# A gated time-mix and expert block on 8 cores: splitting all of the first tile's down products, plain up products for the third tile

## What was changed

The first tile's third group of down products is split as the others are; its low part is made by ScalarE's negated copy and an accumulating transfer on GpSimd's queue. The weights and the bias are loaded in another order. The third tile's up products are plain float32, so the split form is left to the last tile alone, and the copies of the up weights come later in ScalarE's list. The last tile's quotient is done in halves. Four filler matmuls are added before the first normed transposes and two after them. The low part of the up bias moves from VectorE to GpSimd, and the lists of VectorE, ScalarE and GpSimd are reordered.

```diff
--- before.py
+++ after.py
@@ -21,8 +21,7 @@
 WD_COLS = NC * sum(GROUP)
 SLOT = P + 1
 KB = 64
-SPLIT_UP = 2
-PLAIN = NG - 1
+SPLIT_UP = 3
 EPS = 1e-5
 
 
@@ -79,7 +78,6 @@
         decay_row = sb("decay_row", [P, NC, 2, SLOT])
         recip = sb("recip", [P, 2, NC, P])
         normed = sb("normed", [P, C])
-        n_all = sb("n_all", [P, NC, P])
         n_hi = sb("n_hi", [P, NC, P], F32R)
         n_lo = sb("n_lo", [P, NC, P], F32R)
         act_h = sb("act_h", [P, NG, PER_G, BOT])
@@ -127,7 +125,7 @@
 
         HALVES, WHOLE = [(0, 2), (2, NC)], [(0, NC)]
         PARTS = [HALVES] + [WHOLE] * (NT - 1)
-        CUTS = [HALVES] * (NT - 1) + [WHOLE]
+        CUTS = [HALVES] * NT
 
         def count_to(of, t, part=-1):
 
@@ -150,7 +148,8 @@
         wd_in = [sem(f"wd_in{g}") for g in range(NG)]
         wu_in = [sem(f"wu_in{g}") for g in range(NG)]
         out_done = [sem(f"out_done{t}") for t in range(NT)]
-        wd_hi_done, wd_lo_done = sem("wd_hi_done"), sem("wd_lo_done")
+        wd_hi_done, wd_lo_done = [sem(f"wd_hi_done{g}") for g in range(NG)], sem("wd_lo_done")
+        wd_neg_done, wd_sum_done = sem("wd_neg_done"), sem("wd_sum_done")
         wu_hi_done, wu_neg_done = sem("wu_hi_done"), sem("wu_neg_done")
         wu_lo_done = [sem(f"wu_lo_done{g}") for g in range(NG)]
         bu_zero, bu_hi_done, bu_done = sem("bu_zero"), sem("bu_hi_done"), sem("bu_done")
@@ -170,7 +169,7 @@
         bn2_done, mv2_done, ve2_done = sem("bn2_done"), sem("mv2_done"), sem("ve2_done")
         rs2_done = sem("rs2_done")
         norm_done, normT_done = sem("norm_done"), sem("normT_done")
-        n_all_done, n_hi_done, n_lo_done = sem("n_all_done"), sem("n_hi_done"), sem("n_lo_done")
+        n_hi_done, n_lo_done = sem("n_hi_done"), sem("n_lo_done")
         down_done, gate_step, th_done = sem("down_done"), sem("gate_step"), sem("th_done")
         parts_step, combT_sb = sem("parts_step"), sem("combT_sb")
         gelu_done, scale_done, hT_done = sem("gelu_done"), sem("scale_done"), sem("hT_done")
@@ -204,13 +203,14 @@
             load_ctx(1)
             sp.dma_start(bd_raw[:, :], bias_down).then_inc(bd_in, 16)
             load_down(0)
+            sp.dma_start(bu_raw[:, :], bias_up).then_inc(bu_in, 16)
+            load_down(2)
             load_x(2)
             load_down(1)
-            load_down(2)
             load_ctx(2)
-            for g in range(NG):
-                load_up(g)
-            sp.dma_start(bu_raw[:, :], bias_up).then_inc(bu_in, 16)
+            load_up(0)
+            load_up(1)
+            load_up(2)
             load_x(3)
             load_ctx(3)
             for t in range(NT):
@@ -268,17 +268,6 @@
             def add_bias(g):
                 nc.tensor.matmul(down_ps[:, g, 0:GROUP[g]], pm[:, :], group_bias(g), start=False, stop=True) \
                     .then_inc(down_done, 1)
-
-            def down_plain(t, g):
-
-                acc = down_ps[:, g, 0:GROUP[g]]
-                pe.wait_ge(wd_in[g], 16)
-                pe.wait_ge(n_all_done, 1)
-                for c in range(NC):
-                    if c == NC // 2:
-                        transpose_h(t, 0)
-                    nc.tensor.matmul(acc, n_all[:, c, :], wd_at(wd_raw, g, c), start=(c == 0), stop=False)
-                add_bias(g)
 
             def down_high(t, g):
 
@@ -291,8 +280,8 @@
                     pe.wait_ge(x1_done, t + 1)
                 if g == 2:
                     pe.wait_ge(n_lo_done, t + 1)
-                if t < 2:
-                    pe.wait_ge(wd_hi_done, 2 * g + 2)
+                if t == 0:
+                    pe.wait_ge(wd_hi_done[g], 2)
                 for c in range(NC):
                     pe.wait_ge(n_hi_done, parts_to(t, c // 2 if len(PARTS[t]) > 1 else 0))
                     nc.tensor.matmul(acc, n_hi[:, c, :], wd_at(wd_hi, g, c), start=(c == 0), stop=False)
@@ -304,10 +293,12 @@
                 for c in range(NC):
                     nc.tensor.matmul(acc, n_lo[:, c, :], wd_at(wd_hi, g, c), start=False, stop=False)
                 for c in range(NC):
-                    if t >= 1 and g == NG - 1 and c == NC // 2:
+                    if g == NG - 1 and c == NC // 2:
                         transpose_h(t, 0)
-                    if t < 2:
+                    if t == 0 and g < NG - 1:
                         pe.wait_ge(wd_lo_done, NC * g + c + 1)
+                    elif t == 0 and c == 0:
+                        pe.wait_ge(wd_sum_done, 16)
                     nc.tensor.matmul(acc, n_hi[:, c, :], wd_at(wd_lo, g, c), start=False, stop=False)
                 if t == 0 and g == 0:
                     pe.wait_ge(bd_done, 32)
@@ -380,15 +371,17 @@
             transpose_first()
             keep_warm(26)
             transpose_y(0)
-            keep_warm(9)
+            keep_warm(13)
             transpose_normed(0)
+            keep_warm(2)
             down_high(0, 0)
             down_high(0, 1)
             down_low(0, 0)
             transpose_front(1, 0)
             transpose_front(1, 1)
             down_low(0, 1)
-            down_plain(0, 2)
+            down_high(0, 2)
+            down_low(0, 2)
             transpose_h(0, 1)
             for i in range(PER_G):
                 up_plain(0, i)
@@ -475,12 +468,6 @@
                     nc.scalar.activation(n_hi[:, a:b, :].rearrange("p c n -> p (c n)"),
                                          down_ps[:, 2, a * P:b * P], ACT.Copy).then_inc(n_hi_done, 1)
 
-            def norm_whole():
-
-                act.wait_ge(n_lo_done, 1)
-                nc.scalar.activation(n_all[:, :, :].rearrange("p c n -> p (c n)"), down_ps[:, 2, :],
-                                     ACT.Copy).then_inc(n_all_done, 1)
-
             def gelu(t, g):
                 j = NG * t + g
                 act.wait_ge(down_done, j + 1)
@@ -517,7 +504,11 @@
             def down_high(g, half):
                 act.wait_ge(wd_in[g], 16)
                 nc.scalar.activation(wd_pair(wd_hi, g, half), wd_pair(wd_raw, g, half),
-                                     ACT.Copy).then_inc(wd_hi_done, 1)
+                                     ACT.Copy).then_inc(wd_hi_done[g], 1)
+
+            def down_negate(g, half):
+                nc.scalar.activation(wd_pair(wd_lo, g, half), wd_pair(wd_raw, g, half),
+                                     ACT.Copy, scale=-1.0).then_inc(wd_neg_done, 1)
 
             def place_bias(k, half, ready):
                 act.wait_ge(ready, 1)
@@ -558,80 +549,81 @@
             act.wait_ge(bd_zero, 1)
             place_bias(0, bd_hi, bd_hi_done)
             place_bias(1, bd_lo, bd_lo_done)
+            act.wait_ge(bu_in, 16)
+            act.wait_ge(bu_zero, 1)
+            nc.scalar.activation(bu[0:KB, :], bu_raw[:, :], ACT.Copy).then_inc(bu_hi_done, 1)
+            down_high(2, 0)
+            down_negate(2, 0)
+            down_high(2, 1)
+            down_negate(2, 1)
             down_high(1, 0)
+            norm_hi(0)
             down_high(1, 1)
-            norm_hi(0)
             exp_k(1)
             nc.scalar.preload_act_table_set(GELU_TANH)
-            norm_whole()
             scan_copy(1, 0)
             scan_copy(1, 1)
-            up_high(0)
-            up_high(1)
             gelu(0, 0)
             gate_tanh(0)
             gelu(0, 1)
-            up_high(2)
             h_out(0, 0)
-            up_negate(0)
             gelu(0, 2)
             nc.scalar.preload_act_table_set(LN_EXP)
             h_out(0, 1)
             reciprocals(1, 0)
             reciprocals(1, 1)
-            act.wait_ge(bu_in, 16)
-            act.wait_ge(bu_zero, 1)
-            nc.scalar.activation(bu[0:KB, :], bu_raw[:, :], ACT.Copy).then_inc(bu_hi_done, 1)
             shares_copy(0)
             h_out(0, 2)
-            down_high(2, 0)
-            down_high(2, 1)
             exp_k(2)
             nc.scalar.preload_act_table_set(GELU_TANH)
             norm_hi(1)
-            up_high(3)
-            up_negate(1)
-            up_negate(2)
             gelu(1, 0)
             gate_tanh(1)
             scan_copy(2, 0)
             scan_copy(2, 1)
             gelu(1, 1)
-            up_high(4)
             h_out(1, 0)
-            up_high(5)
             gelu(1, 2)
             nc.scalar.preload_act_table_set(LN_EXP)
             h_out(1, 1)
             reciprocals(2, 0)
             reciprocals(2, 1)
-            up_negate(3)
+            up_high(0)
             shares_copy(1)
             h_out(1, 2)
             exp_k(3)
             nc.scalar.preload_act_table_set(GELU_TANH)
-            up_negate(4)
-            up_negate(5)
+            up_negate(0)
             norm_hi(2)
-            up_high(6)
-            up_high(7)
+            up_high(1)
+            up_negate(1)
+            up_high(2)
             gelu(2, 0)
             gate_tanh(2)
             scan_copy(3, 0)
             scan_copy(3, 1)
-            up_high(8)
+            up_negate(2)
             gelu(2, 1)
             h_out(2, 0)
-            for i in range(6, NH):
```

(63 more changed lines are left out.)

## What the kernel has to compute

```python
# x, ctx: (16, 256, 512); per sequence, causal over its 256 rows, per channel
k, v = layernorm(x), ctx
num_t = sum_{s<t} decay^(t-1-s) exp(k_s) v_s + exp(u + k_t) v_t     # WKV scan
den_t = the same with v = 1
x = x + tanh(g_xattn) * num / den
# experts: 8 routed (top 2 of the softmax of the gate) and one shared, bottleneck 128
n = layernorm(x)
rw, sel = top_k(softmax(n @ gate_w.T), 2);  rw = rw / rw.sum()
down = n @ wd[e].T + bd[e];   h = gelu(down) * combine[e]
out = sum_e (h @ wu[e].T) + combine @ bu + gelu(n @ ws_d.T + bs_d) @ ws_u.T + bs_u
x = x + tanh(g_ffn) * out
```

## Where the time went without the edit

| | |
|---|---|
| time, median of 3 runs | 107.65 us (107.18 to 108.02) |
| the profiled execution's own time | 107.94 us |
| its span on the slowest core (core 1) | 106.1 us |
| spans of the 8 cores | 103.8 to 106.1 us |
| busy: TensorE, VectorE, ScalarE, GpSimd | 87.2, 70.7, 58.0, 12.4 us |
| share of TensorE in the chain that ended last | 43% |
| share of VectorE, ScalarE | 25%, 12% |

### Its profile

The page is one execution under the profiler, slowest core; times in us unless marked ns, Lnnn a source line. Parts: engine busy times, 40 slices in busy tenths (PEclk is TensorE's granted clock), DMA queues, the critical chain, the costliest instruction groups (busy, mean ns, idle before and its releaser), DMA issues.

```text
span 106.1 us, 1352 instructions; the slowest of 8 cores (103.8 to 106.1 us)
## 1 busy us (share of the span) xinstructions
PE 87.2 (82%) x428; PEld 69.4 (65%) x428; DVE 70.7 (67%) x172; ACT 58.0 (55%) x115; POOL 12.4 (12%) x30
## 2 busy tenths in 40 slices
PE   0489998499979983899999769999607999999970
PEld 0469988399645430699944328998307689998840
DVE  5445999797699777949997755596775622725220
ACT  4488565482969966636699916557990020233200
POOL 3010101300020033032002060020300200100000
PEclk9999999959999999999999999999985589999999
DMA  2989999996000000029300009600292001100002
GB/s 51 185 231 298 342 317 368 339 314 216 6 0 0 3 0 0 0 99 222 80 0 0 0 0 215 180 0 0 46 213 43 0 3 40 59 0 0 0 0 99
DMA packets 3308, 10.53 MB, mean 99 GB/s; under 512 B 395, under 2 KB 550, under 8 KB 3302
## 3 DMA queue, kind: packets, MB, share of 16 engines
q1 hardware_dynamic: 2834, 8.09, 24.3%
q0 software_dynamic: 432, 2.36, 11.0%
q10 hardware_dynamic: 36, 0.01, 0.0%
HBM read 7.04 MB, written 1.05 MB: 76 GB/s over the span
## 4 chain that ended last, share of the span: by engine, by line
PE 43%; DVE 25%; ACT 12%; issue 9%; POOL 4%; DMA 3%; DVEq 0%; POOLq 0%; ACTq 0%
PE down_ps L298 7%; PE down_ps L305 6%; PE down_ps L311 5%; DVE nd L690 5%; PE up_ps L365 4%; PE up_ps L374 4%; PE up_ps L368 4%; DMA xs<-x 3%; PE front_ps L232 3%; DVE nd L699 3%; PE down_ps L265 3%; POOL rs L919 2%; DVE recip L711 2%; POOL rs L915 2%; DVE nd L709 2%
## 5 line engine op out<-in xcount | busy, mean ns | idle before, releaser
L352 PE MATMUL up_ps<-wu_raw,h_all 128*128 128x512 f32 x36 | 16.8, 592 | 0.0
L227 PE MATMUL up_ps<-sm 128*128 128x128 f32 x78 | 11.4, 313 | 4.1 <-DMA sm<-smalls 4.1
L227 PEld LDWEIGHTS up_ps<-sm 128*128 128x128 f32 x78 | 11.0, 228 | 4.1 <-DMA sm<-smalls 4.1
L492 ACT ACTIVATE act_h<-down_ps 128x384 f32<-128x384 f32 x12 | 5.9, 493 | 11.2 <-DVE lg L749 8.2
L298 PE MATMUL down_ps<-wd_hi,n_hi 128*128 128x384 f32 (+1 forms) x44 | 10.9, 379 | 0.6 <-ACT n_hi L475 0.6
L690 DVE TENSOR_TENSOR_SCAN nd<-decay_row,nd 128x516 f32<-128x516 f32 x8 | 9.8, 1227 | 1.8 <-ACT nd L456 1.7
L305 PE MATMUL down_ps<-wd_hi,n_lo 128*128 128x384 f32 (+1 forms) x44 | 10.3, 358 | 0.0
L311 PE MATMUL down_ps<-wd_lo,n_hi 128*128 128x384 f32 (+1 forms) x44 | 10.3, 344 | 0.0
L475 ACT ACTIVATE n_hi<-down_ps 128x512 fp32r<-128x512 f32 (+1 forms) x5 | 2.5, 511 | 13.6 <-PE down_ps L265 13.6
L298 PEld LDWEIGHTS down_ps<-wd_hi,n_hi 128*128 128x128 f32 x44 | 8.5, 206 | 1.8 <-issue 1.7
L352 PEld LDWEIGHTS up_ps<-wu_raw,h_all 128*128 128x128 f32 x36 | 6.4, 190 | 4.9 <-issue 4.8
(11 more groups left out here) (97 smaller groups left out, 166.8 us busy)
## 6 DMA issues: line engine op xcount, KB each, us to landing
wu_raw<-w_up SPq DMA_DIRECT2D x3, 768.0 KB, 14.9
wu_lo<-wu_raw POOLq DMA_DIRECT2D x3, 768.0 KB, 5.7
wd_raw<-w_down SPq DMA_DIRECT2D x2, 768.0 KB, 11.0
xs<-x SPq DMA_DIRECT2D x4, 256.0 KB, 7.1
cv<-ctx SPq DMA_DIRECT2D x4, 256.0 KB, 9.1
out<-xs SPq DMA_DIRECT2D x4, 256.0 KB, 2.0
wd_raw<-w_down SPq DMA_DIRECT2D x1, 784.0 KB, 7.7
bu_raw<-bias_up SPq DMA_DIRECT2D x1, 128.0 KB, 17.3
```

The source lines that it names most:

```text
L227: nc.tensor.matmul(up_ps[:, 0:P], ident, ident, start=True, stop=True)
L352: mm = nc.tensor.matmul(up_ps[:, :], h_all[:, i, :], wu_raw[:, i, :], start=(i == 0), stop=(i == NH - 1))
L492: nc.scalar.activation(act_h[:, g, :, :].rearrange("p i b -> p (i b)"), down_ps[:, g, at:at + GROUP_H], ACT.Gelu).then_inc(gelu_done, 1)
```

## Forecast, written ahead of the run

TensorE was taken to bound the end, with waits and half-clock stretches ahead of its closed last stage. Gains of 2.5 + 0 + 0.5 + 3 = 6 us, lowered to 5.5 for new waits, gave 102.1 us, range 99.0 to 105.6.

## Timing with the edit

Change in run time: -3.1%.

The kernel after takes 104.10 us (median of 4 runs, 103.94 to 104.82) against 107.57 us (107.18 to 108.02, 4 runs): a ratio of 0.969, 95% interval 0.963 to 0.975. The forecast was 102.1 us, range 99.0 to 105.6. The direction and the range held; of the 5.5 us of gain foretold, 3.5 came. Executions in which one die ran at a lower clock, or that took over 1.5% longer than the fastest of the same kernel, are left out of every median here, and the kernel before, run again beside the experiments, gave 108.36 and 107.92 us in the two that remained.

What follows compares the result with a forecast made beforehand.

Steps and rivals of the forecast that it cites:

- the plain form of the third tile's up products: Tile 2 to 3: five of nine plain products run in idle time; last down products 3.5 us earlier, 3 counted.
- the transposes of the last quotient: Tile 2 to 3: these transposes should end 1.5 us earlier, with four plain products after them instead of eighteen split ones.
- tile 0: First tile: filler, up-weight high parts gone and a split third group at no extra TensorE cost, together about 2.5 us gained.
- the way to 110 us: Tile 0: accumulating transfer lands some 8 us late, TensorE waits and cools, end near 110 us; chance of slower 0.06.
- the 0.5 us set aside for new waits: Whole kernel: something lost to new waits, so 5.5 us of gain was said instead of the summed 6.
- The filler term: Tile 0: four more warm-up products fill the idle before the normed transposes, about 1.5 us back on the high products.
- the two copies of up weights ahead of the first GELU: Tile 0: the two high parts of up weights that delayed the first GELU by 1.04 us go away.
- Tile 1: Residual about 1 us earlier, eaten again by the exponential and a 1.28 us table load ahead of ScalarE's norm copy; net 0.
- Tile 1 to tile 2: Stage between these tiles: fewer weight copies on ScalarE, about 0.5 us gained.
- The last stage: From tile 3's down products at 88.28 to the end: closed TensorE work, on which the change does not act.

## Review

### Why the prediction was right about the direction and too high about the gain

**The main cause of the gain is the plain form of the third tile's up products.** It was foretold as a gain of 3 us between the down products of tile 2 and those of tile 3; the stage went from 23.43 to 19.60 us, 3.83 less, which is more than the whole fall of the median from 107.57 to 104.10. That form alone, put into the kernel before, brought the stage to 20.90 us and the time to 105.8. It costs TensorE more cycles (nine plain products of 0.86 us, 7.7 together, against 27 split ones, 6.3 for all of them), and still wins, because five of the nine run while VectorE makes the last quotient, and four, not eighteen split ones, are left behind it. The other 1.30 us of the stage go with the rest of the change: the third GELU starts 1.14 us earlier in the stage because copies of the up weights no longer stand ahead of it on ScalarE, and the halved quotient leaves two transposes instead of four behind it. The prediction gave the whole stage to the plain form, expected 3.5 us of it and counted 3, so its term came out 0.8 us too small, and the plain form's own part (2.53) is less than that term. It also expected the transposes of the last quotient to end 1.5 us earlier; they ended 1.75 us earlier in the stage, but the plain form alone gave only 0.45 of that.

What the half clock cost here is less than its length suggests. On core 5 of the kernel before TensorE was at half clock from 78 to about 81.5 us only, and the chain there went over VectorE and GpSimd and not over TensorE's products; its stage took 22.95 us against 23.43 on the slowest core. From the start of the last quotient's transposes to tile 3's down products that core took 7.63 us, and the kernel before with the plain form alone 5.58. The 2.05 us between them are about 1.25 for one plain product where three split ones stood behind the normed transposes, about 0.4 for a low part that VectorE no longer makes ahead of its statistics, and 0.45 for the four transposes, which took 1.10 us at half clock and 0.65 at full. On the slowest core, at half clock for longer, the same way took 8.12 us. So of the plain form's 2.53 us there, some 0.9 are the clock and the larger part is the order of the work. These are readings of the traces; no run changed the clock alone.

**The step that failed is tile 0.** The prediction said that splitting the first tile's third group costs TensorE no more than the plain form, counted 2.5 us of gain for the tile, and in that term priced no wait for the split form's low part. The products themselves bear the first out: with the loads of the up weights held back, the cores on which TensorE then waited for no transfer took 21.81 us from tile 0 to tile 1 with the split form, and 21.82 is the figure of the plain one. The first GELU started 2.65 us earlier (25.80 against 28.45). But the low part of the weights comes by an accumulating transfer, and TensorE waited for it 2.21 us at the first use. The third GELU started at 32.55 against 32.07, and the stage took 24.64 us against 23.87: 0.77 us slower where 2.5 faster were expected. With this group plain again, and all else as in the kernel after, the stage took 21.82 us and the kernel 101.84 us. So 2.05 of the 2.5 us foretold for tile 0 were there without the split (23.87 less 21.82), and the wait that came with the split took them back and 0.8 us more. That wait is the main cause why the gain was 3.5 us and not 5.5: without it the kernel is 2.3 us faster.

The prediction did name this transfer, but as the way to 110 us with a landing 8 us late, and left it out of the likeliest case but for the 0.5 us set aside for new waits. It landed 2.2 us late. Its price was taken from the median in the quiet, 5.7 us, though the DMA engines of the kernel before were full up to about 24 us. Issued at 19.50 it took 10.4. When the loads of the up weights waited for it, it took 6.3 us, so running beside those loads is what cost it 4 us. That kernel gained nothing (104.24 us), since on five cores TensorE then waited 0.5 to 1.5 us for the up weights: both had to come in the same stretch, and this edit only changed their order.

The Trainium skill, in "DMA: Bandwidth & Descriptors", section "Issuing engines are not separate DMA queues", says that transfers started by ScalarE, SyncE or GpSimd end up on the same 16 DMA engines and interleave. The traces agree: 10.4 us among the loads, 6.3 without them.

**The wait cost more than it lasted.** It ended at 29.94, and from 30 to 32 us TensorE's clock was 0.50 on the slowest core. The clock fell on four of the eight cores (mean 0.79 from 28 to 36 us), which had waited 2.21 to 2.28 us; the other four, which had waited 1.74 to 2.25, kept 1.00. The cores that kept it went from tile 0 to tile 1 in about 23.4 us (23.1 to 23.6), the others in 24.5 to 24.6, so of the 2.8 us that the plain form wins back on the slowest core about 1.6 are the wait and 1.2 the clock.

**The filler term was right on the slowest cores.** It said that the added filler matmuls keep TensorE at full clock in tile 0, and that this is worth about 1.5 us. With the plain group and without the added filler, three of eight cores were down to 0.72 from 20 to 26 us and took 23.3 us for the stage against 21.8; the kernel took 103.03 us against 101.84. Five cores lost nothing, but the slowest one is what is timed. In the kernel before the two cores at half clock took 23.87 us and the five at full clock 22.36, again 1.5. Without the split the rest of the change in tile 0 is then worth 0.54 us (22.36 to 21.82). The prediction had set down 1 for it, the time of the two copies of up weights ahead of the first GELU.

**Tile 1 was right: net 0.** The prediction weighed a residual 1 us earlier against the exponential and the table load that now stand ahead of ScalarE's norm copy. From the third GELU of tile 0 to tile 1's down products it took 12.46 us after and 12.48 before. The norm copy was 2.3 us behind the start of its transposes, and TensorE waited 1.33 us for it. Both halves of the argument show: the normed transposes started 9.38 us behind that GELU instead of 10.74, and the down products 3.08 us behind the transposes instead of 1.74. With the shift of the next tile put ahead of the residual (and the first tile's third group plain) the kernel took 101.25 instead of 101.84 us, so the order that was predicted to be neutral gives away 0.6 us.

**Tile 1 to tile 2 was right:** 0.5 us foretold, 0.58 measured (20.30 to 19.72). That fewer weight copies on ScalarE are the reason was not tested by itself. The last stage, which was said to be closed work of TensorE, was 17.8 us in both.

In sum 5.5 us were forecast and 3.5 measured. The span of the slowest core fell by 4.0 in the profiled executions: 0.3 from an earlier start, -0.8 up to tile 1's down products, 0.6 and 3.8 in the two stages behind. The first tile missed its term by 3.3 us; that the sum is off by only 2 is in part luck, since the third tile gave 0.8 and the start 0.3 that nobody had counted, and 0.5 had been set aside. With the first tile's third group plain the kernel took 101.84 us, close to the forecast of 102.1.

### What to carry to other kernels

A matmul form that costs TensorE more cycles was the faster one here, where the engine waited: count what can run ahead of the wait and what must run behind it, not the sum. A transfer moved to another place had another price (10.4 us for 5.7); take it from the load of the DMA engines there, and if its end is on the path, put that price into the likeliest case. The wait ahead of dense work was paid twice on those cores whose clock fell, and with eight cores the slowest is timed.

### What the runs showed of the hardware

- Nearly the same short idle on TensorE lowers the clock on some cores and not on others. With nine filler products every core stood idle for 1.25 us ahead of the normed transposes, and 3 of 8 went down to half clock between 21 and 22 us. After the wait for the transfer 4 of 8 did (waits of 2.21 to 2.28 us; the four that kept full clock had waited 1.74 to 2.25). The stage is 1.5 and about 1.2 us longer on those. In the traces of this case the clock was 0.50 or 1.00; 0.72 and 0.79 are means of stretches. The Trainium skill, "TensorE: Matmul & The Clock Gate", Part 1, states two levels as well, 1.2 and 2.4 GHz; the traces agree.
- An accumulating transfer of 768 KB took 10.4 us beside the loads, 6.3 us once they were held back, and transfers of the same kind and size (for the up weights) 5.7 in the quiet.
